# Moving one group's gate work among the experts' steps, and six unread matmuls per batch in place of seven

**Trace summary.** How to read it: one execution, slowest core, us unless ns; L and a number is a source line. 1 busy time by engine, 2 the same in 40 slices (tenths; PEclk the granted TensorE clock), 3 DMA queues, 4 the chain that set the end, 5 groups by cost and what they waited for, 6 DMA issues and landing times.

```text
span 275.9 us, 5966 instructions
## 1 busy us (share of the span) xinstructions
PE 238.1 (86%) x2023; PEld 120.8 (44%) x2023; DVE 228.6 (83%) x567; ACT 206.5 (75%) x417; POOL 148.8 (54%) x251
## 2 busy tenths in 40 slices
PE   0579899899999997976999899995998999999982
PEld 0334555555555555633343334442443444444430
DVE  4864999999999987856999998799659898988971
ACT  3534798998999895567898868785668889878870
POOL 2952455555666553382677775455345655655561
PEclk9999999999999996556899999999999999999998
DMA  3557900000000000000297334420058797799301
GB/s 68 169 149 205 318 19 4 2 4 2 2 0 2 5 2 0 2 2 7 69 139 140 112 123 131 126 88 0 2 101 164 157 151 224 149 139 167 92 0 38
DMA packets 19021, 22.59 MB, mean 82 GB/s; under 512 B 2816, under 2 KB 11312, under 8 KB 18992
## 3 DMA queue, kind: packets, MB, share of 16 engines
q1 hardware_dynamic: 18416, 22.21, 35.4%
q10 hardware_dynamic: 576, 0.01, 0.1%
HBM read 21.03 MB, written 1.18 MB: 81 GB/s over the span
## 4 chain that ended last, share of the span: by engine, by line
PE 61%; DVE 17%; POOL 8%; issue 6%; ACT 3%; DMA 3%; SPq 1%; POOLq 0%; DVEq 0%; ACTq 0%
PE bank L1162 9%; PE bank L1164 9%; PE bank L1163 9%; PE bank L1109 9%; PE bank L1069 8%; PE bank L1033 4%; POOL hidl L466 3%; DVE bank L972 3%; PE bank L1054 3%; PE bank L1022 2%; DVE q2T L777 2%; DVE hid L992 2%; DVE gated L982 2%; PE bank L1043 2%; PE bank L1078 2%
## 5 line engine op out<-in xcount | busy, mean ns | idle before, releaser
L466 POOL TENSOR_TENSOR hidl<-hid,hidh 128x512 f16<-128x512 f32 x64 | 73.6, 1159 | 61.7 <-ACT hidh L625 61.6
L1162 PE MATMUL bank<-xh,w1h 128*128 128x512 f16 x128 | 50.2, 392 | 2.3 <-POOL w1l L408 1.6
L625 ACT ACTIVATE hidh<-hid 128x512 f16<-128x512 f32 x64 | 40.1, 626 | 15.9 <-DVE hid L992 15.0
L1163 PE MATMUL bank<-xh,w1l 128*128 128x512 f16 x128 | 49.8, 389 | 0.0
L1164 PE MATMUL bank<-xl,w1h 128*128 128x512 f16 x128 | 49.8, 389 | 0.0
L734 DVE TENSOR_REDUCE bank<-bank 128x4 f32<-128x512 f32 x64 | 42.4, 683 | 3.8 <-PE bank L1033 3.7
L513 ACT ACTIVATE prob<-bank 128x512 f32<-128x512 f32 x64 | 37.9, 593 | 10.0 <-PE bank L1054 9.2
L658 ACT ACTIVATE bank<-bank,b1a 128x512 f32<-128x512 f32 x56 | 36.6, 654 | 11.0 <-PE bank L1164 10.7
L982 DVE SCALAR_TENSOR_TENSOR gated<-bank,call 128x512 f32<-128x512 f32 x56 | 38.1, 680 | 4.6 <-DMA call<-gates_dram 3.3
L972 DVE TENSOR_SCALAR bank<-bank,b1b 128x512 f32<-128x512 f32 x46 | 34.5, 749 | 2.3 <-PE bank L1164 2.3
L992 DVE SCALAR_TENSOR_TENSOR hid<-bank,gated 128x512 f32<-128x512 f32 x46 | 31.8, 691 | 1.6
(11 more groups left out here) (136 smaller groups left out, 439.0 us busy)
## 6 DMA issues: line engine op xcount, KB each, us to landing
call<-gates_dram SPq DMA_DIRECT2D x56, 256.0 KB, 8.7
call<-in_ctx_dram SPq DMA_DIRECT2D x16, 128.0 KB, 2.1
w1f<-in_L_ffn_w_dram SPq DMA_DIRECT2D x1, 2048.0 KB, 10.5
xall<-in_x_dram SPq DMA_DIRECT2D x16, 64.0 KB, 2.0
out_dram<-outb SPq DMA_DIRECT2D x4, 256.0 KB, 3.7
gates_dram<-gate_rows SPq DMA_DIRECT2D x16, 8.0 KB, 1.4
b2r<-in_L_ffn_b_dram SPq DMA_DIRECT2D x2, 8.0 KB, 3.0
len_i<-in_itok_Bx_dram ACTq DMA_DIRECT2D x1, 8.0 KB, 3.1
```

Of the source, the lines that this page charges most:

```text
L466: nc.gpsimd.tensor_tensor(hidl[e % HID_SLOTS][:, :], hid[k % RING][:, :], hidh[e % HID_SLOTS][:, :], ALU.subtract).then_inc(hidl_ready, 1)
L625: nc.scalar.activation(hidh[e % HID_SLOTS][:, :], hid[k % RING][:, :], ACT.Copy).then_inc(hidh_ready, 1)
L1162: nc.tensor.matmul(dst, wh, ah, start=start, stop=False)
L1163: nc.tensor.matmul(dst, wl, ah, start=False, stop=False)
```

**Old kernel.**

- median of 3 runs: 277.9 us (277.75 to 278.44)
- the profiled execution's own time: 277.64 us
- its span in the trace: 275.9 us
- mean granted TensorE clock: 0.952
- PE busy: 238.1 us (86%)
- DVE busy: 228.6 us (83%)
- ACT busy: 206.5 us (75%)
- POOL busy: 148.8 us (54%)
- chain that ended last, by engine: PE 61%, DVE 17%, POOL 8%, issue 6%, ACT 3%, DMA 3%

**Reference program.**

```
x = x + tanh(g_xattn[0]) * xattn(ctx_2048, layernorm(x), b, itok)     # softmax over 128 keys, 16 heads
xn = rmsnorm(layernorm(x)) * norm_scale
logits = xn @ wg + bg                                                 # (tokens, 16)
vals, idx = top_k(logits, 4);  gates = softmax(vals)
gate_full = einsum('tke,tk->te', one_hot(idx, 16), gates)
h = einsum('th,ehd->etd', xn, w1) + b1[:, None, :]                    # 16 experts, 256 wide
a = minimum(h[..., ::2], 7);  b = clip(h[..., 1::2], -7, 7)
s = a * sigmoid(1.702 * a) * (b + 1)
y = einsum('eti,eih->eth', s, w2) + b2[:, None, :]
out = x + tanh(g_ffn[0]) * (layernorm(x) + einsum('eth,te->th', y, gate_full))
```

**Patch.** In each batch's step the first place of unread matmuls takes three instead of four and the second keeps three. In group 1, VectorE marks the four largest gates of batches 12 to 15 at expert 2 (was 8) and sums and normalises them at expert 5 (was 9); GpSimd splits them at expert 7 (was 10). TensorE still transposes them at expert 12, and the copies stay at experts 13 and 14. SyncE stores them ahead of the load for step 40 instead of ahead of that for step 32.

```diff
@@ SyncE, the loop over the gate loads, k from 8 to 63
-                if k == 2 * E:
+                if k == 2 * E + GATE_SLOTS:
                     sp.wait_ge(gate_rows_ready, 2)
                     store_gates(12, 4, 0, 2)
                 if k == E * (G - 1):
                     sp.wait_ge(gates_stored, 16 * B)
                 load_gate(k)
@@ GpSimd, group
-                    if n == 1 and e == LAST_GATES - 2:
+                    if n == 1 and e == LAST_GATES - 5:
                         split_gates(1)
@@ VectorE, group
-                    if n == 1 and e == LAST_GATES - 4:
+                    if n == 1 and e == LAST_GATES - 10:
                         marked_gates(1)
-                    if n == 1 and e == LAST_GATES - 3:
+                    if n == 1 and e == LAST_GATES - 7:
                         summed_gates(1)
                         softmax_gates(1)
@@ TensorE, step
-                keep_clock(4 if exists(2) else 0)
+                keep_clock(3 if exists(2) else 0)
                 if exists(1):
                     logits(b + 1, 1 - par, 2)
...
                 keep_clock(3 if exists(2) else 0)
                 if exists(2):
                     front_T(b + 2, par)
```

**Effect.** Faster: a run takes 2.7% less time than it did.

The changed kernel takes 271.16 us (median of 4, 269.58 to 273.92) against 277.95 us (median of 4, 277.75 to 278.44) for the kernel before. The ratio is 0.9734, with a 95% interval of 0.9675 to 0.9794: faster by 2.7%.

A forecast was written before the change was run, and what follows sets the result against it. TensorE's give-out interval in group 1, 38.2 us against 32.2 us for the next, capped the gain at 6.0 us; less 1.7 us for remaining gate work, 4.3 us: 277.9 - 4.3 = 273.6 us, range 272.1 to 275.6 us.

The forecast's parts named there:

- two waits in group 1: Group 1: TensorE's 3.6 us for the gate split and VectorE's 3.1 us for a gate tile both go, 6.7 us as listed.
- The cap: Interval between group 1's give-outs, 38.2 us against 32.2 us for the next: at most 6.0 us can come back.
- What stays of the gate work: Group 1, VectorE: late gates' marking (0.67 us), sums and product still cost time in a nearly full stretch, charged 1.7 us.
- Attention: Attention part, 6.07 us per batch: one unread matmul less becomes idle time on TensorE, gain counted as 0.
- The feared fall of the clock in attention: Attention: three batches at clock 0.50, each some 4 us longer, giving about 286 us; chance of any slower result 0.07.

**Why the prediction missed its range.**

**Main cause of the measured outcome: right.** The change was expected to take away two waits in group 1, TensorE's for the split of the late gates and VectorE's for a gate tile whose load stood behind a store. It did. TensorE gives out each finished group at the same point of the next one; the interval between the first two of these give-outs fell from 38.16 to 32.71 us, and this 5.45 us is nearly the whole difference of the two profiled spans (275.9 and 270.3 us). These two gone waits are the main cause of the measured 277.95 to 271.16 us. With forming and splitting moved alone (the store where it was, seven unread matmuls) the interval was 34.18 us (3.98 less); the moved store took it on to 32.71 us (1.47 less). With the moved gates and store but seven unread matmuls the kernel took 271.25 us, against 271.16 us for the whole change.

**The cap: right for the profiled execution, too low for the kernel.** The prediction took the next group's interval, 32.2 us, as the floor, so that at most 6.0 us could come back. The traced interval ended 0.55 us above that floor. The medians, however, fell by 6.8 us, more than the cap. The cap came from one execution, in which the clock did not fall behind TensorE's wait; in a profiled execution in which it fell the same interval was 40.39 us, so 8.2 us lay above the floor. The prediction weighed the clock only as a danger in attention and counted nothing for it in this wait.

**What stays of the gate work: this is the step that failed.** The prediction charged 1.7 us for the late gate work, because it would now stand "in a stretch where TensorE and VectorE are both nearly full". The work on VectorE did take about that long in the changed kernel: 0.68 us of marking (171.33 to 172.01) and 0.98 us of sums and product (177.79 to 178.77). (The prediction's own parts, 0.67 us and two to three times that behind it, would add to 2.0 to 2.7 us and not to 1.7.) But it was not paid. What the late gates cost is 0.55 us, and that is TensorE's own: four float16 and one float32 transpose between the matmuls. With VectorE's work done twice, 1.1 us more, the interval stayed at 32.71 us and the kernel took 271.08 us. In an undisturbed stretch of the kernel before VectorE was busy for 20.18 of 22 us (92%), which reads as full, but TensorE was busy for 20.93 us (window, length, busy PE, PEld, DVE, ACT, POOL, granted clock, DMA share, GB/s):

```profile
208.00:230.00 22.00, 20.93 (x99) 9.46 (x99) 20.18 (x32) 18.50 (x32) 12.62 (x12) 1.00 0.88 161
```

TensorE sets the pace there. In the changed kernel the stretch with the late gate work in it, 157 to 180 us, has VectorE busy for 21.14 and TensorE for 22.38 of 23 us. The kernel gives the two engines a ring of three pairs of banks, so VectorE can fall behind for a step and catch up; that this is what hid the work is our reading, and no run changed the ring. The error of the charge is 1.15 us of the 2.4 us between forecast and median. With 0.55 us in its place the forecast would have been about 272.4 us, which is inside the range, so this step alone does not explain the miss.

VectorE's own work also became shorter. Before, the last product of the gates took 1.03 us, in the timeline of GpSimd (POOL) and VectorE (DVE):

```profile
187.65 1.16 POOL L466 TENSOR_TENSOR hidl<-hid,hidh 128x512 f16<-128x512 f32 x1 [0.37 <-ACT hidh L625]
187.86 1.03 DVE L829 TENSOR_TENSOR gate<-chosen,grec 128x64 f32<-128x64 f32 x1
```

It ended at 188.89, just after GpSimd's subtraction at 188.81. In the kernel after it has no such neighbour:

```profile
176.81 1.17 POOL L466 TENSOR_TENSOR hidl<-hid,hidh 128x512 f16<-128x512 f32 x1
...
177.79 0.27 DVE L819 SCALAR_TENSOR_TENSOR chosen<-marked,expo 128x64 f32<-128x64 f32 x1
...
178.55 0.22 DVE L829 TENSOR_TENSOR gate<-chosen,grec 128x64 f32<-128x64 f32 x1
```

The Trainium skill, page "SBUF — State Buffer", section "SBUF: two separate sides", says that a VectorE instruction with two inputs in SBUF and a GpSimd instruction that reads SBUF take one port pair as an exclusive lock: whichever starts first has it for the whole instruction, and the other waits. The trace agrees: 1.03 us beside GpSimd's subtraction, 0.22 us without it.

**Attention: right in its period, open in the rest.** The prediction counted 0 for the sixth matmul. A batch takes 6.07 us in both traces. Six unread matmuls in place of seven, and nothing else, gave a ratio of 0.9951 (0.9919 to 0.9983), but with the gates moved the same edit was worth only 0.1 us. The feared fall of the clock in attention did not come: the granted clock is 1.00 up to 103 us with six as with seven.

**The rest of the miss: open.** The terms as measured in the traces give 277.95 - 5.45 - 0.1 = 272.4 us, and the median is 1.2 us lower. That rest is not settled. Three kernels with the two waits gone (the whole change, seven unread matmuls, the work done twice) have medians of 271.16, 271.25 and 271.08 us, so the low value is hardly the luck of four executions; but the 95% interval of the ratio reaches up to 0.9794, which is 272.2 us and inside the range. Two sources of differences of this size stand in the traces.

The first is the start. TensorE begins at a slow pace and reaches the fast one at a time that changes from execution to execution. In the profiled execution of the kernel before, the four unread matmuls at 25.10 us still ran slowly:

```profile
24.08 1.08 PE L1069 MATMUL bank<-prob,vst 128*32 128x128 f32 x16
25.10 1.89 PE L1109 MATMUL bank<-idh 128*128 128x512 f16 x4
```

With forming and splitting of the late gates moved alone, which touches nothing before 170 us, they ran fast:

```profile
23.87 0.65 PE L1069 MATMUL bank<-prob,vst 128*32 128x128 f32 x16
24.44 1.04 PE L1109 MATMUL bank<-idh 128*128 128x512 f16 x4
```

The second batch's transposed query is copied at 30.26 us in the one and at 28.47 us in the other, and the first give-out comes at 175.78 and 174.06 us: the 1.7 us are still there. In the kernel before with its wait filled, the same copy comes at 32.16 us and the give-out at 177.11 us. So kernels that are alike up to 170 us stood 3 us apart there. The Trainium skill, page "TensorE: Matmul & The Clock Gate", section "Part 1: The HAM clock gate", says that the number of slow matmuls at the start differs from run to run of the same kernel, and the traces agree. The three first times of the kernel before (277.75 to 278.44 us) hid this; over 40 later executions it ran from 275.59 to 280.90 us, and its median was 278.37 us on one chip and 277.39 us on another.

The second is the clock behind TensorE's wait. With the store moved alone, the granted clock fell to 0.50 after the 3.6 us of idleness and 9 matmuls began in 3 us where the kernel before began 16. With only the sixth matmul taken out it fell to 0.50 within the wait, and the interval was 40.39 us, 2.23 us longer than in the profiled execution of before, where it did not fall. That execution has a mean clock of 0.943. If this mean marks the fall, 10 of 23 executions of the kernel before had it on one chip and 2 of 17 on the other; times 2.23 us that is, as an estimate, 1.0 and 0.3 us of the mean time, which go with the wait. The medians agree in direction only: the two waits were worth 7.1 us on the first chip (278.37 to 271.25 us, with seven unread matmuls) and 6.3 us on the second (277.39 to 271.08 us, with six and the work done twice), where the traces have 5.45 us. When 14 unread matmuls filled the wait, on the second chip, no execution was above 278.65 us where the kernel before had two above 280, and the median was the same (277.51 against 277.39 us). So the fall of the clock can be a part of the 1.2 us, it is not shown to be, and some tenths of a us remain without a cause even then.

**What to carry to other kernels.**

Price a stage by the interval between two repeats of the same point, set beside an undisturbed repeat; the excess over it is the cap for that one execution, and a wait that the change removes may be longer or dearer in others. Of the work that stays, ask first whether it stands on the engine that paces the stage: here TensorE's 0.55 us was paid and VectorE's 1.7 us was not, though VectorE was busy 92% of the time. A store in an in-order DMA queue that waits for late data holds back every load behind it, so put it behind the loads that don't need it. A handful of near-equal times at the start of a study is no measure of a kernel's spread.

**What the runs showed of the hardware that was not expected.**

- The same idle time of TensorE, 3.6 us in one place of the program, went with a fall of the granted clock to 0.50 in two executions (for about 3 and 6 us) and left it at 1.00 in a third. The longer fall went with 2.23 us more from give-out to give-out. The Trainium skill, page "TensorE: Matmul & The Clock Gate", section "HAM oscillation — how this bites in real kernels", describes idle gaps between bursts of matmuls after which the next burst starts slow; the traces agree for two of these executions and not for the third.
- Between 20 and 27 us the windows of the kernel before list a granted clock of 1.00 while matmuls of 512 columns began every 0.43 us (three took 1.46 us and four 1.89 us), twice the 0.215 us of later ones. There the pace of the matmuls told of the slow start, and the clock column did not.
- A float32 product of 64 columns on VectorE, with both inputs in SBUF, took 0.22 us alone and 1.03 us beside a GpSimd subtraction of 1.16 us.
- On VectorE, 1.1 us of added work in a stretch in which it was already busy for 21.14 of 23 us (92%) and TensorE for 22.38 us left the interval at 32.71 us.
